# Turned maxima and outputs move from the ring of maxima into the score banks, in two attentions

### What is the reference?

```python
def L0_attn_ref(x, ...):            # 16 heads of 16
    q, k, v = heads(x @ q_w.T + q_b), heads(x @ k_w.T + k_b), heads(x @ v_w.T + v_b)
    q, k = apply_rope(q), apply_rope(k)
    probs = softmax(einsum('bhqd,bhkd->bhqk', q, k) * Dh ** -0.5)
    out = einsum('bhqk,bhkd->bqhd', probs, v).reshape(B, S, D)
    return out @ out_w.T + out_b

def L0_ffn_ref(hidden, ...):
    x = rmsnorm(hidden, ln1_w)
    attn = causal_attention(x, Wq, Wk, Wv, Wo)     # 16 heads of 16, masked above the diagonal
    mod = 0.1 * tanh(attn @ A)
    h = rmsnorm(hidden, ln2_w)
    gate = silu(h @ W_in_base.T + mod * (h @ A) @ B)
    return hidden + (gate * (h @ W_up_base.T)) @ W_down.T

x = x + layernorm(L0_attn_ref(layernorm(x), ...))
x = x + layernorm(L0_ffn_ref(layernorm(x), ...))
```

### What was edited?

The turned maxima and the turned outputs leave the ring and take a score bank each, numbered with the pieces of scores in one order that TensorE writes and ScalarE reads. In a half they stand behind the first piece of a later step: the maxima in step 2 (first attention) or 1 (second), the outputs in step 4 or 2; VectorE inverts the sums at step 6 or 3. They were turned at the start of a half (step 0, and step 1 for the outputs). The ring holds the maxima alone (and, in the last group, the first products of the next stage), and its semaphore counts them directly. Below is the diff, cut; what is left out puts the new numbers where the old ones were waited for.

```diff
...
@@ -662,10 +658,6 @@
                 while u < len(units) and sum(area[:u + 1]) <= done:
                     here.append(("max", *units[u]))
                     u += 1
-                if i == 0 and g >= 0 and turned[0] < GROUPS:
-                    here.insert(1 if causal else 2, ("turn", *turned))
-                if i == 1 and done_before[0] >= 0:
-                    here.append(("out", *done_before))
                 if g == GROUPS - 1:
                     here += [("front", n) for n, at in enumerate(behind.FRONT) if at == (c, i)]
                 out.append(here)
@@ -674,26 +666,13 @@
         halves = [(g, c) for g in range(GROUPS) for c in range(HALVES)]
         first_ring = [("max", *u) for u in units_of(0)] + [("max", *u) for u in units_of(1)]
-        first_ring.insert(len(units_of(0)) + 1, ("turn", 0, 0))
         ring_number, turn_after = {}, {}
-
-
-        read = []
-        taken = copied = 0
         for where in [-1] + halves:
             for entry in first_ring if where == -1 else sum(ring_of(*where), []):
-                ring_number[where, entry] = len(read)
-                if entry[0] in ("turn", "out"):
-                    copied += 1
-                    read.append((turned_free, copied))
-                else:
-                    taken += 1
-                    read.append((ring_free, taken))
-                    if entry[0] == "max":
-                        c = entry[1] // CT
-                        turn_after[0 if where == -1 else where[0] + 1, c] = taken
-        last_out = len(read)
-        read.append((ring_free, taken + 1))
+                ring_number[where, entry] = len(ring_number)
+                if entry[0] == "max":
+                    turn_after[0 if where == -1 else where[0] + 1, entry[1] // CT] = len(ring_number)
+        last_out = len(ring_number)
         front_number = {entry[1]: n for (where, entry), n in ring_number.items() if entry[0] == "front"}
@@ -705,20 +684,25 @@
             first = slot(number) * SLOT
             return ring[first // 2][:, first % 2:first % 2 + SLOT, :]
-        piece_number, step_number, step_end = {}, {}, {}
+
+
+        TURN_AT, OUT_AT, INVERT_AT = (1, 2, 3) if causal else (2, 4, 6)
+
+        def banks_of(g, c, kt):
+            work, i = [("piece", g, c, piece) for piece in pieces_of(g, kt, c)], kt - key_tiles(c)[0]
+            if i == TURN_AT and (g, c) != halves[-1]:
+                work.insert(1, ("turn", *halves[HALVES * g + c + 1]))
+            if i == OUT_AT and (g, c) != halves[0]:
+                work.insert(1, ("out", *halves[HALVES * g + c - 1]))
+            return work
+
+        bank_number, step_number, step_end = {("turn", 0, 0): 0}, {}, {}
         for g, c in halves:
             for kt in key_tiles(c):
                 step_number[g, c, kt] = len(step_number)
-                for piece in pieces_of(g, kt, c):
-                    piece_number[g, c, piece] = len(piece_number)
-                step_end[g, c, kt] = len(piece_number)
-
-        def turn_number(g, c):
-            where = -1 if (g, c) == halves[0] else (g - 1, 1) if c == 0 else (g, 0)
-            return ring_number[where, ("turn", g, c)]
-
-        def out_number(g, c):
-            return ring_number[(g + 1, 0) if c else (g, 1), ("out", g, c)]
+                for work in banks_of(g, c, kt):
+                    bank_number[work] = len(bank_number)
+                step_end[g, c, kt] = len(bank_number)
         def steps_until(g, c):
             return step_number[g, c, key_tiles(c)[-1]] + 1
...
@@ -774,7 +758,7 @@
                 whole, hi, lo = max_parts[c][:, 1, :].bitcast(F32), max_parts[c][:, 0, :], max_parts[c][:, 1, :]
                 n = 2 * (HALVES * g + c)
-                pool.wait_ge(*read[turn_number(g, c)])
+                pool.wait_ge(exp_done, bank_number["turn", g, c] + 1)
                 nc.gpsimd.tensor_copy(hi, whole).then_inc(split_done, 1)
                 pool.wait_ge(split_done, n + 1)
                 nc.gpsimd.tensor_tensor(lo, whole, hi.bitcast(F32), ALU.subtract).then_inc(split_done, 1)
@@ -791,7 +775,7 @@
             split(0, 0)
             portions = behind.prepare(pool)
             for g, c in halves:
-                for kind, *of in sum(ring_of(g, c), []):
+                for kind, *of in sum((banks_of(g, c, kt) for kt in key_tiles(c)), []):
                     if kind == "turn":
                         split(*of)
                     elif kind == "out":
@@ -802,29 +786,29 @@
         @block.scalar
         def _(act):
-            def exps(g, c, kt, between=None):
-
+            def exps(g, c, kt):
                 j = step_number[g, c, kt]
                 if j >= 2:
                     act.wait_ge(pv_done, j - 1)
-                for i, piece in enumerate(pieces_of(g, kt, c)):
-                    _, h, heads, lo, hi = piece
-                    n = piece_number[g, c, piece]
-                    act.wait_ge(s_full, n + 1)
-                    nc.scalar.activation(probs[j % 2][:, h:h + heads, lo:hi], s_ps[n % SB][:, 0:heads * (hi - lo)].rearrange("p (n w) -> p n w", n=heads),
-                                         ACT.Exp, scale=SCALE).then_inc(exp_done, 1)
-                    if between and i == between[0]:
-                        copy_turned(*between[1:])
+                for work in banks_of(g, c, kt):
+                    if work[0] == "piece":
+                        _, h, heads, lo, hi = work[-1]
+                        n = bank_number[work]
+                        act.wait_ge(s_full, n + 1)
+                        nc.scalar.activation(probs[j % 2][:, h:h + heads, lo:hi], s_ps[n % SB][:, 0:heads * (hi - lo)].rearrange("p (n w) -> p n w", n=heads),
+                                             ACT.Exp, scale=SCALE).then_inc(exp_done, 1)
+                    else:
+                        copy_turned(*work)
             def copy_turned(kind, g, c):
-                number = turn_number(g, c) if kind == "turn" else out_number(g, c)
-                act.wait_ge(ring_full, number + 1)
+                n = bank_number[kind, g, c]
+                act.wait_ge(s_full, n + 1)
                 if kind == "turn":
                     if g:
                         act.wait_ge(placed[c], 32 * g)
-                    nc.scalar.copy(max_parts[c][:, 1, :].bitcast(F32), bank_of(number)[0:GH * CT, 0, 0:P]).then_inc(turned_free, 1)
+                    nc.scalar.copy(max_parts[c][:, 1, :].bitcast(F32), s_ps[n % SB][0:GH * CT, 0:P]).then_inc(exp_done, 1)
                 else:
-                    nc.scalar.copy(o_sb[c][:], bank_of(number)[:, 0, :]).then_inc(turned_free, 1)
+                    nc.scalar.copy(o_sb[c][:], s_ps[n % SB][:]).then_inc(exp_done, 1)
             def copy_o(g, c):
                 act.wait_ge(pv_done, steps_until(g, c))
@@ -834,12 +818,9 @@
             before.buffers(act)
             copy_turned("turn", 0, 0)
-            turn_at = (0, 2) if causal else (1, 0)
             for g, c in halves:
-                turned = {entry[0]: entry for here in ring_of(g, c) for entry in here if entry[0] in ("turn", "out")}
                 for i, kt in enumerate(key_tiles(c)):
-                    exps(g, c, kt, (*turn_at[1:], *turned["turn"]) if i == turn_at[0] and "turn" in turned else
-                         (0, *turned["out"]) if i == 2 and "out" in turned else None)
+                    exps(g, c, kt)
                     if i == 0 and (g or c):
                         copy_o(*((g, 0) if c else (g - 1, 1)))
                     if g == GROUPS - 1 and behind.FRONT_ACT is not None and behind.FRONT[behind.FRONT_ACT] == (c, i):
...
@@ -873,7 +854,7 @@
             def invert(g, c):
                 o_t = o_sb[c][:].rearrange("p (n c) -> p n c", c=VW)
-                dve.wait_ge(*read[out_number(g, c)])
+                dve.wait_ge(exp_done, bank_number["out", g, c] + 1)
                 if g:
                     dve.wait_ge(divided, HALVES * (g - 1) + c + 1)
                 nc.vector.reciprocal(rden[c][:], o_t[:, :, HD]).then_inc(rden_done, 1)
@@ -887,18 +868,16 @@
                     dve.wait_ge(ring_full, number + 1)
                     if number == front_number[0]:
                         dve.wait_ge(pv_done, steps_until(GROUPS - 2, 1))
-                    behind.take_front(dve, *rest, bank_of(number), ring_free, read[number][1] - 1)
+                    behind.take_front(dve, *rest, bank_of(number), ring_free, number)
             for entry in first_ring:
-                if entry[0] == "max":
-                    take(0, -1, entry)
+                take(0, -1, entry)
             for g, c in halves:
                 for i, here in enumerate(ring_of(g, c)):
-                    if i == 3 and (g or c):
+                    if i == INVERT_AT and (g or c):
                         invert(*((g, 0) if c else (g - 1, 1)))
                     for entry in here:
-                        if entry[0] in ("max", "front"):
-                            take(g + 1, (g, c), entry)
```

(84 more changed lines are left out.)

### Where does the old version spend its time?

One profiled execution on the slowest core, in us unless ns is written; L12 is line 12 of the kernel. 1 busy time (PEld: TensorE's weight loads), 2 busy tenths in 40 slices (PEclk: granted clock), 3 DMA queues, 4 the chain that ended last, 5 costly groups with the idle time before them and its releaser, 6 DMA issues.

```text
span 1892.0 us, 35986 instructions
## 1 busy us (share of the span) xinstructions
PE 1808.7 (96%) x13888; PEld 1022.1 (54%) x13904; DVE 1332.2 (70%) x1914; ACT 1141.1 (60%) x2188; POOL 383.2 (20%) x435
## 2 busy tenths in 40 slices
PE   6998999999999999999888899999999999999997
PEld 5883333333333333334555555555555547888886
DVE  6878888999889999872765777777777733433333
ACT  3330788888888888887333266676667763333332
POOL 5432111100000000001111122323310102344333
PEclk9995999999999999999999699999999999999999
DMA  6594334445433333301689656675747401211110
GB/s 236 202 265 101 63 52 62 61 62 81 63 52 52 55 52 52 52 19 25 229 258 305 119 92 100 99 109 79 102 63 92 66 11 48 72 62 44 44 45 23
DMA packets 176589, 173.71 MB, mean 92 GB/s; under 512 B 80076, under 2 KB 132828, under 8 KB 174396
## 3 DMA queue, kind: packets, MB, share of 16 engines
q1 hardware_dynamic: 172860, 164.09, 44.0%
q0 software_dynamic: 1648, 5.13, 0.8%
q10 hardware_dynamic: 1936, 2.50, 0.4%
HBM read 98.85 MB, written 71.30 MB: 90 GB/s over the span
## 4 chain that ended last, share of the span: by engine, by line
PE 72%; DVE 18%; ACT 3%; issue 3%; DMA 2%; POOL 1%; SPq 1%; POOLq 0%; ACTq 0%; DVEq 0%
PE a_s L965 18%; PE a_o_ps L992 17%; DVE rmax L872 13%; PE a_ring L941 7%; PE g_gate_ps L1967 5%; PE g_down_ps L2006 5%; PE g_up_ps L1967 5%; PE r_pair_ps L536 4%; PE a_ring L979 2%; ACT a_p L814 2%; PE a_s L911 2%; PE r_v_ps L523 1%; PE f_row_ps L1522 1%; PE a_ring L911 1%; DMA k_scr<-f_parts 1%
## 5 line engine op out<-in xcount | busy, mean ns | idle before, releaser
L814 ACT ACTIVATE a_p<-a_s 128x512 f32<-128x512 f32 (+1 forms) x1632 | 869.7, 590 | 286.1 <-PE a_s L965 175.3
L872 DVE TENSOR_REDUCE rmax<-a_ring 128x1 f32<-128x1024 f32 (+3 forms) x944 | 891.4, 966 | 167.7 <-PE a_ring L941 133.1
L992 PE MATMUL a_o_ps<-a_p,v 128*32 128x256 f32 (+3 forms) x5624 | 486.6, 422 | 1.1 <-ACT a_p L814 0.5
L941 PE MATMUL a_ring<-k,q 62*128 62x512 f32 (+3 forms) x896 | 347.5, 465 | 8.9 <-DVE rmax L872 8.8
L965 PE MATMUL a_s<-q,k 64*128 64x512 f32 (+3 forms) x1132 | 350.0, 401 | 6.0 <-ACT a_p L814 2.8
L941 PE MATMUL a_ring<-a_k,a_q 62*128 62x512 f32 (+3 forms) x896 | 322.0, 431 | 0.0
L965 PE MATMUL a_s<-a_q,a_k 64*128 64x512 f32 (+3 forms) x1044 | 311.4, 390 | 3.9 <-ACT a_p L814 3.2
L965 PEld LDWEIGHTS a_s<-q,k 64*128 64x128 f32 x1132 | 171.2, 190 | 165.6 <-ACT a_p L814 128.5
L965 PEld LDWEIGHTS a_s<-a_q,a_k 64*128 64x128 f32 x1044 | 153.4, 185 | 137.8 <-ACT a_p L814 106.9
L992 PEld LDWEIGHTS a_o_ps<-a_p,v 128*32 128x32 f32 x5624 | 113.2, 108 | 207.2 <-issue 100.5
L941 PEld LDWEIGHTS a_ring<-k,q 62*128 62x128 f32 x896 | 156.9, 204 | 39.1 <-DVE rmax L872 32.2
(11 more groups left out here) (203 smaller groups left out, 2393.2 us busy)
## 6 DMA issues: line engine op xcount, KB each, us to landing
v<-v_scr SPq DMA_DIRECT2D x64, 256.0 KB, 12.6
q<-q_scr SPq DMA_DIRECT2D x108, 128.0 KB, 7.2
k<-k_scr SPq DMA_DIRECT2D x54, 256.0 KB, 9.0
a_q<-q_scr SPq DMA_DIRECT2D x96, 128.0 KB, 7.3
a_k<-k_scr SPq DMA_DIRECT2D x48, 256.0 KB, 9.3
v_scr<-r_v SPq DMA_DIRECT2D x8, 1024.0 KB, 4.4
q_scr<-r_parts SPq DMA_DIRECT2D x16, 512.0 KB, 4.1
k_scr<-r_parts SPq DMA_DIRECT2D x16, 512.0 KB, 3.4
```

The source lines that it names most:

```text
L814: nc.scalar.activation(probs[j % 2][:, h:h + heads, lo:hi], s_ps[n % SB][:, 0:heads * (hi - lo)].rearrange("p (n w) -> p n w", n=heads), A ...
L872: nc.vector.tensor_reduce(out, scores, AX.X, ALU.max).then_inc(ring_free, 1)
L941: last = nc.tensor.matmul(ps[:, bank, at:at + hi - lo], q[rows, qt // CT, h + i, qt % CT * P:(qt % CT + 1) * P], k[rows, h + i, lo:hi], st ...
L992: last = nc.tensor.matmul(o_ps[h * VW:(h + 1) * VW, lo:hi], va[g % VSETS][:, kt, h, :], probs[j % 2][:, h, lo:hi], start=kt == 0 and lo == ...
```

### How long did it take before?

| | us |
|---|---|
| median of 3 executions | 1895.06 (1890.59 to 1901.49) |
| the profiled execution, its own time | 1893.85 |
| its span in the profile | 1892.0 |
| PE busy in the span | 1808.7 (96%) |
| DVE busy | 1332.2 (70%) |
| ACT busy | 1141.1 (60%) |
| POOL busy | 383.2 (20%) |

### What happened to the run time?

Slower: a run takes 1.1% more time than it did.

The kernel became slower: 1918.78 us (median of 4, 1912.42 to 1928.26) against 1893.24 us (median of 4); ratio 1.011, 95% interval 1.0074 to 1.0147. The ratios here are estimated from the single executions and are not the quotients of the medians beside them (1.0135 here). The profiled execution took 1918.88 us, its span is 1917.1 us. PE was busy for 1817.1 us (8.4 more), DVE 1333.8, ACT 1151.9 (10.8 more), POOL 383.2. None of PE's 8.4 us lies in the first attention; the rise lies from the last group of the second attention on, where its clock is lower. So the time came in as waits and as clock.

A forecast was written before the change was run, and what follows sets the result against it. In the first attention TensorE, VectorE and ScalarE were taken to run close to one another. Saving 0.3 us a half, 31 times, about 9 us, plus about 2 us in the second attention gave 1884 us, range 1862 to 1901.

The forecast's parts named there:

- The gain: First attention: turned maxima's 0.61 us wait for VectorE and hold of a ring slot go; net 0.3 us a half.
- The outputs: First attention: four transposes of the outputs, 0.63 us, and ScalarE's copies stay; the ring slot held until the copy goes free.
- The price: First attention: third piece behind a turned tile meets a score bank not yet read, 0.2 to 0.4 us per tile.
- The period of a half: First attention: a half takes 21.3 us against 19.7 undisturbed; about 1.6 us goes at turns and the outputs' copy.
- The second attention: Second attention: the ring has four slots and little waits on them; about 2 us saved.
- The strongest way to slower: Second attention's short halves: maxima turned 2.2 us later, placed after TensorE's first use, 1 us at 15 halves; 1910 us.

### Why was the prediction wrong?

The prediction said 9 us saved in the first attention, 2 us in the second, 1884 us in all. The kernel came out 1.1% slower (ratio 1.011, interval 1.0074 to 1.0147). The main cause is the first attention: its waits grew by 12.6 us (655.7 to 668.3 us between the first and the last copy of finished outputs, at full clock both times), and with the change made in that attention alone the stage took the same 668.3 us. Most of it comes with the turned maxima: with the copy of the finished outputs they cost 0.85 us a half in the ring and 1.22 us in the score banks, where a tile behind the first piece of a step delays first ScalarE's exponentials and then TensorE's third piece.

- **The gain: the wait of the turned maxima for VectorE (0.61 us) and the hold of one of the ring's two double slots go, 0.3 us a half net.** This step failed. The net does not follow from its terms: 0.61 us less two prices of 0.2 to 0.4 us is between -0.2 and 0.2, so 0.3 needs a hold worth 0.1 to 0.5 us, and that was never priced. The 0.61 us before the weight load was no measure of the gain either: TensorE's multiplications stood idle for 0.21 us only. That idle time did go, but the turned maxima with the copy of the finished outputs cost 0.85 us a half in all before and 1.22 us in the score banks. In the ring the stall fell together with ScalarE's copy of the finished outputs; with the tiles kept in the ring but moved to the later steps, away from that copy, the two cost 1.15 us and the stage took 665.9 us. In the banks the copy hides nothing: beside it, at ScalarE's old steps, they cost 1.25 us (stage 669.6 us), because the third piece of the step then waits 0.77 us for its bank. The 0.37 us more a half over 30 halves would be 11.1 of the 12.6 us; by the run that moved the outputs alone (next point) 9.6 of them come with the maxima.
- **The outputs.** The prediction counted transposes and copy as work that stays and hoped for the slot. They cost 1.12 us a half before, 1.14 after, 1.14 in the ring at the later step. Leaving the maxima in the ring at their old place and moving the outputs alone to the banks gave a stage of 658.7 us, 3.0 more than before.
- **The price: the third piece behind a tile meets a bank not yet read, 0.2 to 0.4 us for each.** The mechanism was right, and TensorE's wait before that piece measured 0.29 us for each; but the products with V behind it start 0.55 us late, more than the price. What was also missing is that this comes on top of the delay from the transposes, because both engines wait for each other in turn: ScalarE needs the products with V before its next exponentials, TensorE needs a bank that ScalarE has read. Placed behind the first piece a tile delays first the one and then the other (0.59 + 0.55 us for the outputs). Placed behind the third piece, with the same banks and steps, the outputs cost 0.78 us and the stage 642.4 us: 25.9 us less than the change, 13.3 less than before, and the kernel was 0.93% faster than before (ratio 0.9907, interval 0.9880 to 0.9934). That shows that a tile behind the first piece is what costs in the banks: with the bank and the later step kept, the loss turns into a gain. The two halves of the cost, TensorE's and ScalarE's, are read from the timelines and were not changed one at a time. Whether the ring with the tiles behind the third piece would do as well was not tried. The Trainium skill ("TensorE: Matmul & The Clock Gate", section "Architectural detail: the array is 16× 32×32, not 1× 128×128") states that ScalarE and VectorE work strictly first in, first out. The timelines agree: the copy of a tile always ran between the exponentials where the program has it, 0.58 to 0.60 us for the outputs, and the ones behind it waited.
- **The period of a half.** 21.3 us was taken from 15 turns in 320 us; the copies of finished outputs stand 21.67 and 21.91 us apart. The loss at the turns was 2.0 to 2.2 us a half rather than 1.6. This made the stake larger and did not change the sign.
- **The second attention, said to be about 2 us faster.** It was slower: short halves 8.92 to 9.45 us, long ones 21.46 to 21.19, together 0.26 us a group, and about the same (0.25) with the change made there alone. The prediction gave no working for its gain. TensorE's waits for an exponential before a score product doubled, from 14 to 28 times between its first half and its last group (3.9 to 7.8 us in all). Why the short half loses more than the long one wins was not tried.
- **The strongest way to slower (placement comes too late, 1910 us).** It did not come that way: the placement did land later (2.9 us instead of 1.8), but TensorE waited for it only once, at the start of the second attention, 3.8 us before a weight load, and the kernel before has the same wait there with 2.9 us. The time was lost elsewhere.
- **The clock.** Of the 25.1 us between the two profiles about 10 are not the change's waits. The profile after has 133 us at the lower of TensorE's two levels (1.2 instead of 2.4 GHz), the one before 106; the 27 us more lie in the last group of the second attention and behind it. Over the 114 executions whose clock is known (of the kernels before and after and of six variants between them), with a level for each kernel, the span rises by 0.37 us for each us at half clock, with a standard deviation of 1.4 us about the line, so 27 us are 10. The Trainium skill (the same page, section "Terms") puts the penalty at half of that time; here it is less, and the measurement decides. At an equal 100 us of half clock the fit gives 1905 us after and 1891 before: 14 us, 0.75%. The same fit puts the kernel with the first attention changed alone 11.4 us above the one before, the second alone 3.9 us, and the tiles behind the third piece 14.8 us below. An extra stretch at half clock around the last group (17 to 31 us) also stood in the profiles of four kernels whose second attention is unchanged, and the kernel before has executions at either clock, so the changed second attention is not needed for it. Whether the change makes it more frequent stays open: of the 14 executions with a changed second attention none had a mean clock of 0.973 or more, of the 100 without 28 had.

### What carries over to other kernels?

Where two engines take turns (one waits for a buffer of the other, the other for its results), try extra work where the engine that will have to read it still has work of its own in hand (here behind the third piece of four: 0.78 us for the outputs); ahead of the very product the other waits for, it was paid for on both engines (1.14 us). And before a stall is taken out, look at what else happens in the same step: stalls that fall together can be paid once, and spreading them over quiet steps can cost more than the stall that one removes (in the ring 0.85 us together, 1.15 us apart).

### What did the runs show of the hardware that was not expected?

- A program on one core, with the same instructions, took times some 10 us apart. On one chip its 31 executions fell into two groups, 10 at 1890.5 to 1893.3 us with a mean granted clock of 0.973 to 0.975 and 21 at 1898.1 to 1905.7 us with 0.964 to 0.970; on another chip 19 spread from 1891.4 to 1907.1 us (0.974 to 0.965) without such a gap. In six of the eight profiles 17 to 31 us at half clock stand around the last group of the second attention, in two (the kernel before, and the ring at the later steps) none. TensorE was 94 to 97% busy in the six (37.72 of 40 us at a clock of 0.88 in one). Why the clock fell was not tried.
- Two products of 62 and 64 rows on the two halves of TensorE's rows start together, and two such pairs take 0.66 us (490.57 to 491.24 us in the kernel after). When one partner has to wait, the other runs alone, and the time is not won back: with the tiles in the ring at the later steps the partner of the product of 615.27 us started at 615.91, and the four took 1.30 us (615.27 to 616.57).
